# A reordered first phase in an attention layer: batch 1's statistics and scaling earlier, first stack by heads, context turns one unit later

### Which function is being tuned?

```
x = rotate(x, theta, phi)                 # 4 x 512 x 256, pairs of columns turned, one angle pair a batch
emb = silu(sin_emb(timestep)) @ W_ada + b_ada
scale, shift = split(emb[:, None, :], 2)
x = _ln(x) * (1 + scale) + shift
q, k, v = x @ Wq + bq, x @ Wk + bk, x @ Wv + bv        # 16 heads of 16
scores = q @ k.T / 4 + attention_bias                  # bias: 4 x 16 x 512 x 512, f32
scores = where(src_mask, -inf, scores)
ctx = softmax(scores) @ v
x = x + (ctx @ Wo + bo)
h = _ln(x) * g2 + beta2
return x + _gelu2(h @ W1 + b1) @ W2 + b2
```

### What does the change do?

In the first phase the rows x of batches 1 to 3 are loaded ahead of the first bias tiles. ScalarE's cosines of batch 1 move ahead of the first rounding; VectorE's weight split moves behind the norm of batch 0; its rotation (`sines`) and statistics of batch 1 move ahead of and behind the first `first_rest`; the scaling of batch 1 (`hat`), which stood in units 3 to 6, moves ahead of the first exponential, with `low_means` ahead of the first row maximum. The q half of the first store no longer waits for the k half, and the first stack is loaded as one head and then three. In every batch the context turn, the denominators and the division come one unit later. GpSimd's bias row goes from load 16 to load 8 of a batch, with the scaling of batches 2 and 3 earlier.

```
-STATS_ORDER = [0, 2, 3, 1]
-COS_ORDER = [0, 2, 3, 1]
-PV_AT, COPY_AT, CTX_TURN_AT, DENOM_AT, DIVIDE_AT = 4, 6, 7, 10, 10
+PV_AT, COPY_AT, CTX_TURN_AT, DENOM_AT, DIVIDE_AT = 4, 6, 8, 11, 11
-HAT_AT, SCALE_AT, SHIFT_AT = [3, 4, 5, 6], 2, 3
-HAT2_AT, SCALE2_AT, SHIFT2_AT, ROW_AT = [44, 45, 46, 47], 13, 14, 16
+SCALE_AT, SHIFT_AT = 2, 3
+HAT2_AT, SCALE2_AT, SHIFT2_AT, ROW_AT = [32, 33, 36, 37], 11, 12, 8
...
@@ stack
+            if first and g == 0:
+                for dst, m in ((stack_q, 0), (stack_k, 2)):
+                    eng.dma_start(dst[:, 0, 0:1, :], term_rows[m, 0:16].rearrange("(h d) s n -> (d s) h n", h=1)).then_inc(stacked_soon, 16)
+                for dst, m in ((stack_q, 0), (stack_k, 2)):
+                    eng.dma_start(dst[:, 0, 1:4, :], term_rows[m, 16:64].rearrange("(h d) s n -> (d s) h n", h=3)).then_inc(stacked[0], 16)
+                return
@@ store_half
-            eng.wait_ge(rest2, 2)
-            eng.wait_ge(cast2, 2)
+            eng.wait_ge(rest2, side + 1)
+            eng.wait_ge(cast2, side + 1)
@@ sync
-            for c in range(2):
-                load_bias(0, c, first=True)
             for b in range(1, B):
                 sp.dma_start(x_raw[:, NT * b:NT * b + NT, :], x[b].rearrange("(t p) d -> p t d", p=P)).then_inc(x_in[b], 16)
             load_mask(1, B, 1)
-            for c in range(2, RING):
+            for c in range(RING):
                 load_bias(0, c, first=True)
@@ scalar
+            cosines(1)
             for c in range(NC):
                 round_first(c, pair[c])
...
-            for b in COS_ORDER[1:]:
+            for b in range(2, B):
                 cosines(b)
             for t in range(NT, TILES, NT):
                 masks(1, t, t + NT)
             deviations(NT, TILES)
...
+            for i in range(NT, 2 * NT):
+                hat(i)
...
-                    if first and u in HAT_AT:
-                        hat(NT + HAT_AT.index(u))
@@ tensor, qk
-                if u % 16 == 0:
+                if isinstance(b, int) and b == 0 and u == 0:
+                    pe.wait_ge(stacked_soon, MOVES * 16)
+                elif u % 16 == 0 or (isinstance(b, int) and b == 0 and u == 2):
                     pe.wait_ge(stacked[g % 2], (b * 2 + g // 2 + 1) * (MOVES * 16))
@@ vector
-            dve.wait_ge(proj_in, 16 * 6)
-            for i in range(2):
-                (split of w_qk_parts, three lines)
             row_scales(0)
             reciprocals(0, NT, 1)
...
                 norm(t)
+            dve.wait_ge(proj_in, 16 * 6)
+            for i in range(2):
+                (split of w_qk_parts, three lines)
...
+            sines(1)
             first_rest(0, SIDES[0], bank_e[0])
+            statistics(1)
...
-            for b in STATS_ORDER[1:]:
-                if b == 1:
-                    sines(1)
+            for b in range(2, B):
                 statistics(b)
...
+            low_means()
...
-                    if first and u == 1:
-                        low_means()
```

More of the change, by code:

```diff
@@ L238, in rotate_then_attend_then_feed_forward @@
         stored = [sem(f"stored{i}") for i in range(2)]
+        stacked_soon = sem("stacked_soon")
         stacked = [sem(f"stacked{i}") for i in range(2)]
@@ L570, in rotate @@
             def rotate(b):
-                pool.wait_ge(cos_part, 2 * COS_ORDER.index(b) + 2)
+                pool.wait_ge(cos_part, 2 * b + 2)
                 pool.wait_ge(sin_part, 4 * (b - 1))
@@ L719, in _, with hat @@
             deviations(NT, TILES)
+            def hat(i):
+                if i == NT:
+                    act.wait_ge(shift_col, 1)
+                act.activation(X[:, i, :], X[:, i, :], ACT.Identity, scale=rstd[:, i:i + 1], bias=low_mean[:, i:i + 1]).then_inc(hatted, 1)
+            for i in range(NT, 2 * NT):
+                hat(i)
             def exp(b, u):
@@ L744, in copy_back @@
                                bank_m[:, :].rearrange("p (c n) -> p c n", c=NC), ACT.Copy).then_inc(back_out, 1)
[L746 to L750, removed]
             def batch(b, first, last):
@@ L1073, in _ @@
             turn(B - 1, UNITS - 1)
+            ctx_turn(B - 1, HALVES - 2)
             back_turn(B - 1, 0)
@@ L1133, in sine @@
                 if i % 2 == 0:
-                    dve.wait_ge(cos_part, 2 * COS_ORDER.index(b) + i // 2 + 1)
+                    dve.wait_ge(cos_part, 2 * b + i // 2 + 1)
                 src, dst = (v[:, NT * b:NT * b + NT, :].rearrange("p t (n e) -> p (t n) e", e=4) for v in (x_raw, X))
@@ L1150, in statistics @@
                 for i in range(NT * b, NT * b + NT):
-                    dve.wait_ge(stat_done, NT * STATS_ORDER.index(b) + i - NT * b + 1)
+                    dve.wait_ge(stat_done, i + 1)
                     dve.bn_aggr(meanvar[:, i, :], stats[:, i, :]).then_inc(aggr_done, 1)
@@ L1223, in _ @@
                 norm(t)
+            dve.wait_ge(proj_in, 16 * 6)
+            for i in range(2):
+                dve.wait_ge(w_rounded, i + 1)
+                dve.scalar_tensor_tensor(out=w_qk_parts[:, 1, :, D * i:D * i + D], in0=w_qk[:, :, D * i:D * i + D],
+                                         scalar=1.0 if i else DH ** -0.5, in1=w_qk_parts[:, 0, :, D * i:D * i + D],
+                                         op0=ALU.mult, op1=ALU.subtract).then_inc(w_split, 1)
             dve.wait_ge(wscaled, 1)
```

### Where does the old version spend its time?

The page is one execution under the profiler, slowest core; times in us unless marked ns, Lnnn a source line. Parts: engine busy times, 40 slices in busy tenths (PEclk is TensorE's granted clock), DMA queues, the critical chain, the costliest instruction groups (busy, mean ns, idle before and its releaser), DMA issues.

```text
span 470.1 us, 9801 instructions
## 1 busy us (share of the span) xinstructions
PE 429.0 (91%) x3262; PEld 318.7 (68%) x3262; DVE 347.1 (74%) x961; ACT 354.1 (75%) x608; POOL 279.0 (59%) x233
## 2 busy tenths in 40 slices
PE   1694989998989999899999999899998989999996
PEld 1371657776767677576767767677776777888885
DVE  6668868877869888796988889699987465454442
ACT  5476978889978688998868899889999390808070
POOL 0292394879999267999916799899682622020000
PEclk9997899999999999999999999999999999999999
DMA  7996797899998589999867999997943000000101
GB/s 230 357 338 181 257 344 270 266 297 293 367 289 239 199 246 302 288 381 309 257 192 240 305 295 374 306 310 223 346 137 103 0 1 29 16 25 22 41 4 46
DMA packets 71302, 102.56 MB, mean 218 GB/s; under 512 B 4566, under 2 KB 37846, under 8 KB 71254
## 3 DMA queue, kind: packets, MB, share of 16 engines
q1 hardware_dynamic: 71250, 101.96, 68.1%
q10 hardware_dynamic: 4, 0.00, 0.0%
HBM read 87.26 MB, written 14.68 MB: 217 GB/s over the span
## 4 chain that ended last, share of the span: by engine, by line
PE 63%; DVE 12%; ACT 10%; issue 6%; POOL 6%; DMA 1%; DVEq 0%; ACTq 0%; SPq 0%; POOLq 0%
PE bank_t L944 14%; PE bank_c L955 10%; PE bank_s L929 8%; PE bank_t L1049 6%; PE bank_m L863 3%; POOL ring L543 3%; ACT scores L723 3%; PE bank_m L984 3%; PE bank_c L1065 3%; PE bank_m L1065 2%; DVE scores L1263 2%; PE bank_m L873 2%; PE bank_s L934 2%; ACT probs L732 2%; PE bank_s L1049 2%
## 5 line engine op out<-in xcount | busy, mean ns | idle before, releaser
L1263 DVE CUSTOM_DVE_ANT_0 scores<-bank_s,ring 128x512 f32<-128x512 f32 x256 | 169.9, 685 | 44.6 <-PE bank_s L929 26.5
L723 ACT ACTIVATE scores<-scores,row_low 128x512 f32<-128x512 f32 x256 | 176.8, 720 | 24.2 <-DVE row_low L1263 22.7
L543 POOL TENSOR_TENSOR ring<-ring,mask_add 128x1024 f32<-128x1024 f32 x90 | 193.5, 2150 | 0.0
L944 PE MATMUL bank_t<-cst,scores 128*128 128x128 f32 x1024 | 154.6, 274 | 3.4 <-ACT probs L732 2.9
L944 PEld LDWEIGHTS bank_t<-cst,scores 128*128 128x128 f32 x1024 | 127.6, 141 | 35.6 <-ACT scores L723 7.4
L929 PE MATMUL bank_s<-stack_k,stack_q 96*128 96x512 bf16 x256 | 99.7, 390 | 9.4 <-DMA stack_k<-term_rows 4.7
L732 ACT ACTIVATE probs<-bank_t 128x512 f32<-128x512 f32 x160 | 94.0, 588 | 6.8 <-PE bank_t L944 6.0
L1273 DVE COPY probs<-bank_t 128x512 f32<-128x512 f32 x96 | 65.8, 686 | 0.5 <-PE bank_t L944 0.5
L955 PE MATMUL bank_c<-probs,V 128*32 128x256 f32 x1024 | 61.9, 382 | 1.5 <-issue 1.5
L929 PEld LDWEIGHTS bank_s<-stack_k,stack_q 96*128 96x128 bf16 x256 | 25.1, 98 | 32.1 <-DVE row_low L1263 17.0
L955 PEld LDWEIGHTS bank_c<-probs,V 128*32 128x32 f32 x1024 | 30.2, 109 | 23.2 <-issue 6.5
(11 more groups left out here) (151 smaller groups left out, 575.2 us busy)
## 6 DMA issues: line engine op xcount, KB each, us to landing
ring<-in_fside_Bx16xSxS SPq DMA_DIRECT2D x128, 512.0 KB, 6.4
stack_q<-term_rows SPq DMA_DIRECT2D x16, 384.0 KB, 4.3
stack_k<-term_rows SPq DMA_DIRECT2D x16, 384.0 KB, 5.5
term_rows<-parts SPq DMA_DIRECT2D x14, 384.0 KB, 5.1
term_rows<-parts SPq DMA_DIRECT2D x14, 256.0 KB, 4.9
term_rows<-parts SPq DMA_DIRECT2D x18, 128.0 KB, 4.4
probs<-in_x SPq DMA_DIRECT2D x4, 512.0 KB, 9.6
w_raw<-in_L_cond_W SPq DMA_DIRECT2D x2, 1024.0 KB, 7.0
```

What stands on the lines that cost most here:

```text
L543: pool.tensor_tensor(src, src, mask_add[:, bass.ds(b * NT + q, 2), :], ALU.add).then_inc(masked, 1)
L723: act.activation(scores[:, u % NSC, :], scores[:, u % NSC, :], ACT.Exp, scale=-1.0, bias=row_low[:, u % NSC:u % NSC + 1]).then_inc(exped, 1)
L944: mm = pe.transpose(t_bank(b, u)[:, P * k:P * k + P], scores[:, u % NSC, P * k:P * k + P], ident)
L1263: dve.tensor_tensor_reduce(out=scores[:, u % NSC, :], in0=s_bank(b, u)[:, :], in1=ring[:, slot_of(b, c), u % 4 // 2, u % 2, :], scale=-1.0 ...
```

### How fast was the old version?

| what | value |
|---|---|
| time, median of 3 (lowest to highest) | 471.65 us (471.42 to 472.27) |
| profiled execution: its time, its span | 471.95 us, 470.1 us |
| TensorE (PE) busy | 429.0 us, 91% of the span |
| ScalarE (ACT) busy | 354.1 us, 75% |
| VectorE (DVE) busy | 347.1 us, 74% |
| GpSimd (POOL) busy | 279.0 us, 59% |
| DMA | 102.56 MB, mean 218 GB/s |

### What did the forecast say?

From about 46 us on, TensorE was taken to bound the attention. The terms were 471.65 - 3.5 (start-up) - 2.5 (context waits) = 465.6 us, said as 465.8, range 461.8 to 470.5.

### What happened to the run time?

The kernel now needs 3.5% less time.

The changed kernel takes 455.76 us (median; 454.7 to 456.18) against 471.96 us for the kernel before beside it: a ratio of 0.9652, 95% interval 0.963 to 0.9674, or 16.2 us faster. The prediction's 465.8 us (461.8 to 470.5) had the direction, not the size.

The account below looks back on a forecast made before the run.

Parts of the forecast that it names:

- TensorE waits 5.6 us for the copied contexts; one unit more for the turn should save half.: Steady part: turning the context one unit later was to halve TensorE's 5.6 us of waits, saving 2.5 us.
- The bias row in mid-batch is GpSimd work of the same size: 0: Steady part: moving GpSimd's bias row to mid-batch was to gain 0 us, being work of the same size.
- The start-up, 3.5 us: Ahead of and around the first units: reordering was to gain 3.5 us of a possible 6.
- The 4.0 us of batch 1's rotation and statistics: Start-up: VectorE's 4.0 us on the chain before the first row maximum were to fit into its earlier waits.
- the first exponential gains 2 us: Start-up: with batch 1's four scalings, about 2 us, ahead of it, ScalarE's first exponential was to gain 2 us.
- the low clock: Start-up: the granted clock was to stay low (0.80) after the start, one reason to count only 3.5 of 6 us.
- GpSimd's scale and shift: Start-up: ending at 59.5 us on the chain, they could start some 10 us sooner, so first masked biases stop holding TensorE.
- The way it could have ended slower: Each block: the later division holds the next context product, costing 8 us and the contexts' saving: 476 us; chance of slower 0.09.
- The 0.25 us a block: Slower case: the division was to hold the next context product 0.25 us in each of 32 blocks, 8 us in all.

### Why was the prediction wrong in size and right in direction?

**The main cause of the 16.2 us is the context turn (TensorE's transposition of the context that ScalarE has just copied out) with its division (VectorE's, by the sums), one unit later.** These are called the turns below. Alone they gave 10.8 us (461.2 us), and without them the rest of the change came to 465.86 us, 10.1 us slower than the whole. The prediction had counted 2.5 us for them.

**The step that failed: "TensorE waits 5.6 us for the copied contexts; one unit more for the turn should save half."** The wait was the right one, and all of it went; its price was wrong, in three ways.

- Not half but all of the wait went: with the turns alone changed, no wait for the copied context was left.
- The 5.6 us undercounted the standstill. The profile's list of waits measures idle time from the modelled end of the matmul before. By starts, a turn that does not wait follows the matmul before it after 0.11 us; in the kernel before, ten of the 32 turns followed after 0.42 to 1.02 us. The 32 gaps sum to 10.83 us, and 32 x 0.11 is 3.52: 7.3 us of standstill. With the turns alone changed, all 32 are 0.11. (The Trainium skill, "Trainium Kernel Development and Optimization", section Performance Expectations, calls matmul busy time a bad metric for how close a kernel is to its roofline, because matmuls are pipelined. In this trace the idle time beside it needs the same caution: 0.68 for 0.95 us.)
- The division moved with the turn was given nothing. Alone it gave 3.7 us (468.25 us). Before, a copy (0.69 us), the reciprocal (0.20) and the division (0.35) stood between two row maxima, so the next one came 0.5 us late; TensorE waited for row maxima 3.1 us, with the later division 1.3 us. Most blocks made the 0.5 us good by the next unit, so this explains a part of the 3.7 us, and the rest stays open. What is left for the turn itself, 468.25 - 461.2 = 7.05 us, is near the 7.3 us above; the turn was not moved without the division.

**"The bias row in mid-batch is GpSimd work of the same size: 0"** was the second miss. Work of the same size on an engine with time to spare still costs where it holds up the engine that is the bound. The row alone gave 1.2 us (470.86 us). The line of constants beside it, the scaling of batches 2 and 3 moved some ten units forward, which the prediction did not price at all, gave 4.6 us (467.47 us): with ScalarE's part in units 44 to 47, ScalarE was late with its copies soon after, and TensorE waited 2.2 us for probabilities and in two of the context turns. That 3.4 of these 4.6 us come from ScalarE's part in both batches (2 x 1.7) is what the wait list and the unit starts say; that the other 1.2 are GpSimd's was read from the earlier masks, and not tried apart. Why 1.8 us of the row's first 3.0 are lost within four units was not followed.

**The start-up, 3.5 us, was too high.** This is the reordering ahead of the first unit; alone it gave 1.5 us (470.52 us). The 4.0 us of batch 1's rotation and statistics did fit into VectorE's waits, and in the whole change the first row maximum came 2.86 us earlier (42.16 for 45.02 us); 0.8 us of the rest went to two small instructions of VectorE (`low_means`) and a wait for ScalarE, which the change puts ahead of that row maximum. What failed is the next step, "the first exponential gains 2 us": behind the four scalings it came 1.16 us earlier in the whole change (45.60 for 46.76 us) and 0.64 with the first phase alone, and TensorE stood 1.6 to 1.8 us for it. The prediction had named the low clock as a reason to count less, rightly: TensorE's clock was at half its level until 50 us before and after, so that half of this lead was lost again. Another 1.4 us of lead come between units 8 and 16; GpSimd's scale and shift, 10 us earlier as forecast, fit them. How much is left also depends on when the clock comes back in an execution: with the same first phase 1.26 us were left at unit 32 of batch 0 where it came back at 51.2 us, and 2.55 us, without the later turns, where it came back at 49.4.
The Trainium skill ("TensorE: Matmul & The Clock Gate", section What's actually happening) has the half rate as the default state, which activity lifts; the traces agree as far as they show it, with 0.50 granted in the first units, after a stretch with few matmuls, and 1.00 from 50 to 51 us on in the kernel before, the first phase alone and the whole change.

**The way it could have ended slower**, the later division holding the next context product, did not occur: where the prediction feared 8 us, the wait list with the turns alone changed has 0.4 us, once, ahead of that product. The 0.25 us a block behind those 8 us was read from no row.

**The sum.** Alone the four parts gave 10.8 + 4.6 + 1.5 + 1.2 = 18.1 us, together 16.2. Of the 1.9 us between them 1.2 lie among the three smaller parts (7.3 us one by one, 6.1 together): by the unit starts, row and scaling bring 1.2 us each in the first units of batch 1 when alone, and 1.2 in all when together. The other 0.7 us are within the scatter: between executions of the same mean granted clock (0.984 to 0.985) the turns alone gave 10.2 us (461.1 against 471.3). The prediction's own terms add up to 465.65 us; it said 465.8.

### What carries over to other kernels?

On an engine that works through its program in order and is the bound, look at every instruction that needs a result from another engine made in the same step; where the buffers allow it, try it one step later. Here that cost one new wait of 0.7 us and was worth 2%. Price a wait of TensorE by the gap between starts of matmuls, not by the idle time in the list. When work is moved on an engine that has time to spare, look at which unit it leaves, not only at its size: what else stood in that unit decides. And when work is moved ahead of a first step to shorten a chain, ask what it now stands in front of: here the scaling held the first exponential.

### What was not expected of the hardware?

The clock of TensorE came back to the full level at 48.5 to 51.2 us in the eight profiled executions, one of each kernel, and an earlier start did not bring it forward: 48.5 to 50.3 us in the five with the first phase of the kernel before (first row maximum at 44.2 to 45.0 us), 49.4 to 51.2 us in the three with the changed one (41.9 to 42.7 us). In the whole change TensorE worked in bursts ahead of it (1.03 us busy of 2 between 38 and 40 us, 0.59 of 2 between 40 and 42 us), and there the clock fell at 43.2 us, after 38.6 to 41.6 us in those five. With one execution each, a shift of less than the scatter of some 2 us would not show.
